# One stretch of a transformer tower cut into image parts of other sizes, around the product-key search

## The edit

The parts ahead of the keys have 2, 4, 4, 4 and 2 images, and the searches between them take 1, 2, 2, 2 and 2 tiles. The parts behind have 4, 4, 4, 2 and 2. Norm, gates, experts, catch-up and the attention phase take an image range in place of a group number, and the attention's first steps allow for two images. A `before_keys` of two images has 11 beats, an `after_keys` of two has 6.

```diff
-    def left(self, groups):
-
-        return 2 * -(-groups * GT // UNIT) - self.given
-
-
-def catch_up(nc, tag, keys, groups):
+    def left(self, images):
+
+        return 2 * -(-images * N // UNIT) - self.given
+
+
+def catch_up(nc, tag, keys, images):
...
-def norm_group(nc, tag, src, dst, c, ones, eps_col, keys, low=None, eps=1e-5):
-
-    W = GT // 2
+def norm_group(nc, tag, src, dst, images, ones, eps_col, keys, low=None, eps=1e-5):
+
+    lo, W = images[0] * N, len(images) * N // 2
     with phase(nc, tag, "mean", "centered", "squared", "var", "std", "rstd", "normed") as (s, sb, ps):
...
-            make(0)
-            score(0)
-            make(1)
-            score(1)
-            make(2)
+            for m in range(min(3, I)):
+                make(m)
+                if m < 2:
+                    score(m)
...
-            take_qk(0)
-            take_v(0)
-            take_qk(1)
-            take_v(1)
-            exp(0)
-            take_qk(2)
-            take_v(2)
+            for m in range(min(3, I)):
+                if m == 2:
+                    exp(0)
+                take_qk(m)
+                take_v(m)
+            if I < 3:
+                exp(0)
...
-            rotate(0)
-            shift(0)
-            rotate(1)
-            rotate(2)
+            for m in range(min(3, I)):
+                rotate(m)
+                if m == 0:
+                    shift(0)
...
-            def before_keys(g):
-                images = range(g * GROUP, (g + 1) * GROUP)
-                norm_group(nc, f"a0_ln{g}", h, x, g, ones, eps_col, keys)
+            def before_keys(first, end):
+                g, images = first, range(first, end)
...
-            def after_keys(g):
-                images = range(g * GROUP, (g + 1) * GROUP)
+            def after_keys(first, end):
+                g, images = first, range(first, end)
...
             center_values(nc, "a0_center", wa["a0_wkv"])
             nc.scalar.wait_ge(pads, 4)
             nc.tensor.wait_ge(keys_loaded, 16)
             keys.clear(nc.tensor)
-            before_keys(0)
-            find_keys(0, 2)
-            before_keys(1)
-            find_keys(2, 4)
-            before_keys(2)
-            find_keys(4, 6)
-            before_keys(3)
-            catch_up(nc, "keys_all0", keys, 1)
-            after_keys(0)
-            find_keys(6, 9)
+            before_keys(0, 2)
+            find_keys(0, 1)
+            before_keys(2, 6)
+            find_keys(1, 3)
+            before_keys(6, 10)
+            find_keys(3, 5)
+            before_keys(10, 14)
+            find_keys(5, 7)
+            before_keys(14, 16)
+            catch_up(nc, "keys_to4", keys, 4)
+            after_keys(0, 4)
+            find_keys(7, 9)
             src, dst = bsb("src", list(key.shape), I32), bsb("dst", list(key.shape), I32)
             nc.sync.dma_start(src[:, :], dram["f2_src"].rearrange("(p l) -> p l", p=128)).then_inc(edges, 16)
             nc.sync.dma_start(dst[:, :], dram["f2_dst"].rearrange("(p l) -> p l", p=128)).then_inc(edges, 16)
-            catch_up(nc, "keys_all1", keys, 2)
-            after_keys(1)
+            catch_up(nc, "keys_to8", keys, 8)
+            after_keys(4, 8)
             edge_histogram(nc, "f2_hist", src, dst, edges, digit[:, :], zero[:, :], ident, key, hist, keys)
-            catch_up(nc, "keys_all2", keys, 3)
-            after_keys(2)
-            catch_up(nc, "keys_all3", keys, 4)
-            after_keys(3)
+            catch_up(nc, "keys_to12", keys, 12)
+            after_keys(8, 12)
+            catch_up(nc, "keys_to14", keys, 14)
+            after_keys(12, 14)
+            catch_up(nc, "keys_to16", keys, 16)
+            after_keys(14, 16)
             nc.all_engine_barrier()
             nc.clear_and_free_semaphores([edges, keys_loaded, pads] + keys.signals())
             nc.all_engine_barrier()
```

More of the change, by code:

```diff
@@ L370, in keep @@
             self.nc.scalar.copy(self.held[:, :, :], self.sums[:, :, :]).then_inc(self.kept, 1)
-    def left(self, groups):
-        return 2 * -(-groups * GT // UNIT) - self.given
-def catch_up(nc, tag, keys, groups):
+    def left(self, images):
+        return 2 * -(-images * N // UNIT) - self.given
+def catch_up(nc, tag, keys, images):
     with phase(nc, tag) as (s, sb, ps):
-        count = keys.left(groups)
+        count = keys.left(images)
         @on(nc.tensor)
@@ L398, in norm_group @@
         cent, sq, std, rstd = (sb(n, [2 * D, W]) for n in ("cent", "sq", "std", "rstd"))
-        tok = lambda t, a: t[:, c * GT + a * W:c * GT + (a + 1) * W]
+        tok = lambda t, a: t[:, lo + a * W:lo + (a + 1) * W]
         half = lambda t, a: t[a * D:(a + 1) * D, 0:W]
@@ L433, in _ @@
                 dve.wait_ge(s["normed"], 2)
-                V.tensor_copy(low[:, c * GT:(c + 1) * GT], dst[:, c * GT:(c + 1) * GT])
+                V.tensor_copy(low[:, lo:lo + 2 * W], dst[:, lo:lo + 2 * W])
 def attention_rows(nc, tag, x, h, wqk, wv, wo, ident, images, pads, beats, keys_of, *, heads, hp, scale, bias=None, bo=None, keys=N,
@@ L837, in _, with gates_group @@
                 add(m, m % 2)
-def gates_group(nc, tag, wT, ident, tri, c, x, gw, gb, keys_of):
-    E, I = 4, GROUP
+def gates_group(nc, tag, wT, ident, tri, images, x, gw, gb, keys_of):
+    E, I = 4, len(images)
+    lo, width = images[0] * N, I * N
     with phase(nc, tag, "logits", "chain", "shifted", "exped", "weights", "turned", "saved") as (s, sb, ps):
@@ L854, in _ @@
             for b in range(I):
-                mm = nc.tensor.matmul(logits_ps[:, b, :], x[:, c * GT + b * N:c * GT + (b + 1) * N], gw, start=True, stop=True)
+                mm = nc.tensor.matmul(logits_ps[:, b, :], x[:, lo + b * N:lo + (b + 1) * N], gw, start=True, stop=True)
             mm.then_inc(s["logits"], 1)
@@ L870, in _ @@
             act.wait_ge(s["turned"], 1)
-            nc.scalar.activation(wT[:, c * GT:(c + 1) * GT], wT_ps[:, 0:GT], ACT.Copy).then_inc(s["saved"], 1)
+            nc.scalar.activation(wT[:, lo:lo + width], wT_ps[:, 0:width], ACT.Copy).then_inc(s["saved"], 1)
         @on(nc.vector)
@@ L903, in _, with experts_group @@
             V.tensor_tensor(z[:, :, :], z[:, :, :], wide(st[:, 1, :]), ALU.mult).then_inc(s["weights"], 1)
-def experts_group(nc, tag, x, h, wT, pick, hw, c, keys_of, W1, b1, W2, b2, W3, sb3, eb3):
+def experts_group(nc, tag, x, h, wT, pick, hw, images, keys_of, W1, b1, W2, b2, W3, sb3, eb3):
     M = len(W1)
+    lo, n = images[0] * N, len(images) * N
     with phase(nc, tag, "first", "first_saved", "second", "second_saved", "weight", "weighted", "sum", "added") as (s, sb, ps):
-        h1, h2 = (sb(n, [128, 2, GT]) for n in ("h1", "h2"))
+        h1, h2 = (sb(k, [128, 2, n]) for k in ("h1", "h2"))
         p1 = [ps(f"p1{k}", [128, 512]) for k in range(2)]
@@ L916, in experts_group @@
         n2 = [w.shape[1] for w in W2]
-        mine = lambda t: t[:, c * GT:(c + 1) * GT]
+        mine = lambda t: t[:, lo:lo + n]
         @on(nc.tensor)
@@ L923, in first @@
                     pe.wait_ge(s["first_saved"], m - 1)
-                nc.tensor.matmul(p1[m % 2][0:n1[m], 0:GT], W1[m], mine(x), start=True, stop=True).then_inc(s["first"], 1)
+                nc.tensor.matmul(p1[m % 2][0:n1[m], 0:n], W1[m], mine(x), start=True, stop=True).then_inc(s["first"], 1)
             def last(m):
                 if m == 0:
-                    nc.tensor.matmul(acc[:, 0:GT], eb3, mine(wT), start=True, stop=False)
+                    nc.tensor.matmul(acc[:, 0:n], eb3, mine(wT), start=True, stop=False)
                     pe.wait_ge(s["second_saved"], 1)
@@ L931, in last @@
                     pe.wait_ge(s["weighted"], m)
-                of = hw[:, m % 2, :] if m else h2[0:n2[0], 0, :]
-                mm = nc.tensor.matmul(acc[:, 0:GT], W3[m], of, start=False, stop=(m == M - 1))
+                of = hw[:, m % 2, 0:n] if m else h2[0:n2[0], 0, :]
+                mm = nc.tensor.matmul(acc[:, 0:n], W3[m], of, start=False, stop=(m == M - 1))
                 if m == M - 1:
@@ L943, in _ @@
                     pe.wait_ge(s["second_saved"], m - 1)
-                nc.tensor.matmul(p2[m % 2][0:n2[m], 0:GT], W2[m], h1[0:n1[m], m % 2, :], start=True, stop=True).then_inc(s["second"], 1)
+                nc.tensor.matmul(p2[m % 2][0:n2[m], 0:n], W2[m], h1[0:n1[m], m % 2, :], start=True, stop=True).then_inc(s["second"], 1)
                 if m:
@@ L947, in _ @@
                         pe.wait_ge(s["weighted"], m - 2)
-                    nc.tensor.matmul(pw[m % 2][0:n2[m], 0:GT], pick[:, m - 1, 0:n2[m]], mine(wT), start=True, stop=True).then_inc(s["weight"], 1)
+                    nc.tensor.matmul(pw[m % 2][0:n2[m], 0:n], pick[:, m - 1, 0:n2[m]], mine(wT), start=True, stop=True).then_inc(s["weight"], 1)
                     last(m - 1)
@@ L959, in _ @@
                     act.wait_ge(s["second"], m - 1)
-                nc.scalar.activation(h1[0:n1[m], m % 2, :], p1[m % 2][0:n1[m], 0:GT], ACT.Relu, bias=b1[m]).then_inc(s["first_saved"], 1)
```

(31 more changed lines are left out.)

## The program it belongs to

```python
h = h + linear_attention(norm(h))        # L0
h = h + experts(norm(h))                 # L0: shared MLP and best 2 of 4 experts
h = h + alibi_attention(norm(h))         # L1
x = norm(h)
sim    = einsum(x @ Wq_pk, pk_keys)      # per token, 8 heads, two halves of 64 keys
scores = top16(top16(sim[0]) + top16(sim[1]))     # 16 of 4096 rows per head
k, v   = sum of keys_table / values_table rows, weighted by softmax(scores)
h = h + causal_attention(x @ Wq, k, v) @ Wo       # L1, within each image
h = h + window_attention(norm(h))        # L2
```

## The kernel as it stood

| what | us |
|---|---|
| median of three runs | 2572.17 (2570.57 to 2574.48) |
| profiled execution / its span | 2576.58 / 2574.8 |
| first TensorE instruction of the first `before_keys` | 222.8 |
| first TensorE instruction of the first search | 333.1 |
| indices of tile 0 / tile 1 turned | 377.5 / 412.6 |
| second `before_keys`, first TensorE instruction | 416.3 |
| second search, first TensorE instruction | 528.4 |
| last weighing step of TensorE starts | 1742.4 |
| last `after_keys`, first TensorE instruction | 1747.0 |
| edge counts, which follow, first TensorE instruction | 1851.8 |
| GpSimd busy over the span | 1112.5 (43%) |
| TensorE / VectorE / ScalarE busy | 1397.8 (54%) / 1351.9 (53%) / 698.3 (27%) |

### One profiled run, no edit

How to read it: one execution, slowest core, us unless ns; L and a number is a source line. 1 busy time by engine, 2 the same in 40 slices (tenths; PEclk the granted TensorE clock), 3 DMA queues, 4 the chain that set the end, 5 groups by cost and what they waited for, 6 DMA issues and landing times. The chain is left out here.

```text
span 2574.8 us, 36442 instructions
## 1 busy us (share of the span) xinstructions
PE 1397.8 (54%) x13648; PEld 974.6 (38%) x13648; DVE 1351.9 (53%) x3643; ACT 698.3 (27%) x1398; POOL 1112.5 (43%) x1157
## 2 busy tenths in 40 slices
PE   2766624632661467621444463116497776685588
PEld 1553412421441236410334352005397433363444
DVE  2773376374239224496267542004774778476644
ACT  1542323321232223321230031003100276253322
POOL 3210007777777777777778777770100000000000
PEclk9987556655665565665666665555598589755589
DMA  5300001211221222111211121110000000100000
GB/s 190 132 2 9 1 6 51 53 52 51 53 53 49 54 53 52 51 51 48 86 48 42 47 53 52 52 53 4 1 1 2 0 1 0 41 2 1 1 1 5
DMA packets 42309, 96.60 MB, mean 38 GB/s; under 512 B 20206, under 2 KB 22958, under 8 KB 40729
## 3 DMA queue, kind: packets, MB, share of 16 engines
q0 software_dynamic: 33280, 68.22, 10.1%
q1 hardware_dynamic: 5432, 23.82, 2.5%
q10 hardware_dynamic: 3425, 2.27, 0.3%
HBM read 93.97 MB, written 0.27 MB: 37 GB/s over the span
## 5 line engine op out<-in xcount | busy, mean ns | idle before, releaser
L329 POOL DMA_INDIRECT beside_got<-in_f_table,beside_idxT x1040 | 1045.2, 1005 | 474.2 <-issue 316.6
L355 PE MATMUL beside_sums<-beside_got,beside_spread 128*8 128x128 f32 x2080 | 114.3, 392 | 480.4 <-DMA beside_got<-in_f_table,beside_idxT 480.4
L355 PEld LDWEIGHTS beside_sums<-beside_got,beside_spread 128*8 128x8 f32 x2080 | 70.3, 120 | 511.6 <-issue 494.7
L370 ACT COPY beside_held<-beside_sums 128x512 f32<-128x512 f32 x65 | 38.1, 587 | 584.4 <-PE beside_sums L355 583.7
L642 DVE TENSOR_TENSOR f_z<-f_s,tower_causal 65x520 f32<-65x520 f32 x16 | 11.1, 695 | 237.6 <-PE f_s L503 237.5
L1519 PE MATMUL f_edges_c<-f_edges_hot 128*104 128x260 bf16 x960 | 112.2, 281 | 30.9 <-DVE f_edges_hot L1569 30.7
L1519 PEld LDWEIGHTS f_edges_c<-f_edges_hot 128*104 128x104 bf16 x960 | 110.7, 131 | 32.5 <-DVE f_edges_hot L1569 31.5
L1725 PE MATMUL f_gat_banks<-f_gat_z,f_gat_hp 104*32 104x260 f32 x320 | 78.3, 401 | 19.0 <-DVE f_gat_z L1815 19.0
L190 POOL MEMSET f_top_tri<- 65x16 f32 (+1 forms) x2 | 0.3, 128 | 195.3 <-POOLq L2266 185.5
L124 POOL MEMSET f_ln_eps<- 128x1 f32 x3 | 0.3, 98 | 183.1 <-POOLq L2434 87.0
L346 PE MATMUL beside_sums<-tower_ident,beside_held 128*128 128x128 f32 x260 | 62.2, 384 | 24.5 <-ACT beside_held L370 24.4
(11 more groups left out here) (520 smaller groups left out, 3686.1 us busy)
## 6 DMA issues: line engine op xcount, KB each, us to landing
beside_got<-in_f_table,beside_idxT POOLq DMA_INDIRECT x1040
images<-in_x SPq DMA_DIRECT2D x8, 2048.0 KB
w_f_w<-in_f_w SPq DMA_DIRECT2D x1, 1536.0 KB
beside_src<-in_f_src SPq DMA_DIRECT2D x1, 1024.0 KB
beside_dst<-in_f_dst SPq DMA_DIRECT2D x1, 1024.0 KB
w_tok_wv<-in_tok_wv SPq DMA_DIRECT2D x1, 512.0 KB
w_a_wkv<-in_a_wkv ACTq DMA_DIRECT2D x1, 512.0 KB
w_f_keys<-in_f_keys ACTq DMA_DIRECT2D x1, 512.0 KB, 3.3
```

Source lines behind the costliest of these rows:

```text
L329: pool.indirect_dma_start(out=self.got[:, n % RING * UNIT + k, :], out_offset=None, in_=self.table, in_offset=bass.IndirectOffsetOnAxis(ap ...
L355: mm = self.nc.tensor.matmul(self.sums[at:at + 8, k // 4, :], self.spread[:, (n * UNIT + k) % (SLOTS * TP), :], self.got[:, n % RING * UNI ...
L370: self.nc.scalar.copy(self.held[:, :, :], self.sums[:, :, :]).then_inc(self.kept, 1)
```

## Measured

Change in run time: -0.63%.

The changed kernel takes 2555.02 us (median of 4 runs, 2553.47 to 2557.54) against 2571.37 us of the kernel before (4 runs, 2568.71 to 2574.48). The ratio is 0.9937, with a 95% interval of 0.992 to 0.9954: 0.6% faster, 16 us.

What follows compares the result with a forecast made beforehand. The prediction took GpSimd's unbroken line of 1040 gathers to bound the kernel. It summed 2572 - 35 (start) + 42 (break) - 20 (end) - 3 (faster gathers) to 2556 us, with 2540 to 2571 in 8 of 10 cases.

Steps and rivals of the forecast that it cites:

- What bounds the kernel: From first product keys to last table row, GpSimd's 1040 gathers bound; only line start, unbrokenness and work behind count.
- The start: Before the first keys, two images in place of four save 17, 7 and 11 us; gathers start 35 us earlier.
- The break: Between tiles 0 and 1, GpSimd stands still about 42 us; tile 1 comes 185 to 190 us after tile 0.
- The end: In the last part, behind the last gather, two images fewer take about 20 us off, at 4.5 us per attention image.
- Faster gathers: In the gather line, the search for tile 1 no longer slows running gathers: 3 us less.
- The way to the other side: At tile 1, a break of 65 us or more, later tiles late too: about 2582 us; slower was given 0.08.

Runs made afterwards that it cites:

- front half alone: Only the change's parts ahead of the keys and searches, four parts of four images behind, against the kernel before: 2578.28 us, ratio 1.0024.
- back half alone: Only the change's parts behind the keys (4, 4, 4, 2, 2 images), front of the kernel before, against that kernel: 2547.52 us, ratio 0.9912.

## Looking back

### Why the prediction was right in the time, and where its terms were off

The main cause of the measured 16 us is that only two images, in place of four, are left to do when the last gather has landed. With that half of the change alone the kernel took 2547.5 us, 0.88% under the kernel before. The other half, the smaller first part, started the gathers 35 to 41 us earlier and paid it all back in one break of GpSimd (45.6 us): alone it took 2578.3 us, 0.24% over the kernel before. Point by point:

- **What bounds the kernel.** The prediction said that the line of 1040 gathers sets the time, so that its start, its breaks and what runs behind it are all that counts. This held in all kernels: without its break the line was 1360.9 us long before, 1362.6 in the change, 1359.9 with the front half alone, 1361.8 with the back half alone and 1362.4 where four beats were left free, while TensorE's and VectorE's work was cut and placed in five ways.
- **The start, forecast 35 us earlier.** Measured: 40.7. Of these 2.1 come from stages that the change doesn't touch (TensorE's first instruction of the first part is at 220.8 and not 222.8 us), and 38.6 from the part and its search: 18.3 in the linear attention (forecast 17), 9.7 in the row attention (forecast 7), 10.6 in experts, norms and search (forecast 11). Part of this is scatter of one trace: with the back half alone, where the front is that of the kernel before, the line started at 374.9 us, and against that kernel the start is 36.7 us earlier. The first part and search had a mean granted clock of 0.62 there and of 0.58 in the kernel before.
- **The break, forecast 42 us.** Measured: 43.75. The chain was forecast as 160 us of part and search plus 25 to 30 us of beats that wait for gathers just begun, against 145 us of gathers of tile 0. Measured: 189.6 us from turning tile 0 to turning tile 1, with waits of 16.67, 0.31, 8.39 and 3.94 us at beats (places where TensorE stops for a unit's gathers), 29.3 in all. The split is shown by a run in which the first four beats of the part behind tile 0 were left free and their units weighed later: 158.8 us, a break of 12.74, and 29.6 us less time for the kernel. So of the 44 us of standing still, 31 were a matter of where the beats stand and 13 of how long part and search are.
- **The end, forecast 20 us less.** Between the two traces it is 26.6 (109.4 to 82.8 us from the last weighing to the edge counts), but by the times of the back half alone 22.6, with 17 to 29 open. The step took an image of attention at the spacing of the last two images, 4.5 us. The phases of the two traces say otherwise: the first attention with its rows from the table went from 36.0 to 22.9 us and the windowed one from 35.0 to 23.3, so 6.6 and 5.9 us an image. With four images TensorE makes and scores the third and makes the fourth ahead of the first turn, which comes 16.1 us into the phase; with two it comes at 12.9 us. The spacing at the end misses that, and the longer step between the first two images (5.5 us). The granted clock was 0.50 over the tail in both traces, the lower level; where it was 0.60, with the front half alone, the same four images took 102.9 us, which is 20.1 over the tail of the change. So the term is short by up to 6.6 us. No trace has a tail of two images at the higher clock (0.50 to 0.52 in three traces).
- **Faster gathers, forecast 3 us less.** The effect came where it was named and not in the sum. Without a search beside them the 116 gathers of tile 0 took 144.9 us from first to last start, against 147.7. But the line without its break got 1.7 us longer, not shorter, so later gathers gave it back; two kernels with the same front differ by 2.7 us in that length (1362.6, and 1359.9 with the front half alone), so no total of this size can be told from the traces.
- **The way to the other side** that was named, a break of 65 us or more with later tiles late too, did not come: GpSimd waited for indices twice in all, at the start and at tile 1.

The forecast of 2556 us against 2555 measured is thus closer than its terms, and the match to 1 us is in part luck. The traces' own sum, -40.7 + 43.75 + 1.7 - 26.6, is -22 and fits the two profiled executions (23 us apart), while the medians are 16 apart: the profiled execution of the kernel before took 5.2 us more than its median. With the start taken against the back half alone and the tail against the front half alone, kernels that share these stages with the kernel before, the sum is -36.7 + 43.75 + 0.8 - 20.1 = -12. The measured 16 lies between; that the clock of the first part and of the tail makes the difference fits the rows (0.58 and 0.62, 0.50 and 0.60), but no run held the clock fixed.

The 16 gathers of a unit must also land: the last gather starts at 1744.45 us and the weighing of its unit at 1747.03, so 2.6 us from start to use, of which 0.94 is GpSimd's issue. The Trainium skill, page "DMA: Bandwidth & Descriptors", section "Anatomy of one DMA — SWDGE (gpsimd) path", puts the fixed cost of such a DMA at about 2.0 us. The 2.6 us of this trace are of that size; they also hold TensorE's start, and no row splits them.

### What to carry to other kernels

- Where one engine's steady line sets the time, a first piece made smaller starts the line earlier only if the piece lasts until the next one is there. Here 116 gathers last 146 us and the next tile took 190; compare the two before counting the earlier start as gain. Look at the far end too, where less work behind the last item was worth 23 us by itself: the back half alone (2547.5 us) beats the whole change (2555.0).
- A fixed place in a program at which an engine takes over another's results is a wait as soon as the producer is younger than the schedule assumed. Leaving the first four such places free, so that weighing began behind the first landings, gave 30 us with the same work. So when a change shifts a producer against its consumers, walk through the consumers' places with the new times.
- The marginal cost of one more item in a pipelined phase is not the spacing of its last two items; two phases of different length, where the trace has them, say more (here 6 us and not 4.5).
- Compare traces by stage with the granted clock beside each. Here the same 474 matmuls of one stage took 84.3 us busy at 0.58 and 76.9 at 0.62, which moved the stage's end by 4 us, a quarter of the effect in question.

### What the runs showed of the hardware

GpSimd's issue of a gather is steady at 0.94 us with 0.30 between, but not beside every kind of VectorE work. First the search for tile 1 in the kernel before, in the timelines of VectorE and GpSimd:

```profile
403.89 2.29 DVE L1142 TENSOR_TENSOR f_keys_hit<-f_keys_part,beside_count 116x4096 bf16<-116x4096 bf16 x1
406.22 2.29 DVE L1144 TENSOR_TENSOR f_keys_hit<-f_keys_hit,f_keys_wide 116x4096 bf16<-116x4096 bf16 x1
```

```profile
404.65 2.35 POOL L329 DMA_INDIRECT beside_got<-in_f_table,beside_idxT  x1 [0.30 <-issue]
407.31 2.02 POOL L329 DMA_INDIRECT beside_got<-in_f_table,beside_idxT  x1 [0.30 <-issue]
```

TensorE and ScalarE do nothing there (from 378.2 to 412.6 and from 402.6 to 413.2), so VectorE is the only engine whose work lies beside these two long gathers. In GpSimd's timeline of the same kernel at the edge histogram, where VectorE compares bf16 rows of 1518 and 1472 elements:

```profile
1403.04 1.39 POOL L329 DMA_INDIRECT beside_got<-in_f_table,beside_idxT  x1 [0.30 <-issue]
1404.73 0.94 POOL L329 DMA_INDIRECT beside_got<-in_f_table,beside_idxT  x1 [0.30 <-issue]
```

```profile
1413.96 0.95 DVE L1235 TENSOR_TENSOR f_hist_hot_hi<-f_hist_digits,f_hist_digit_of 128x1518 bf16<-128x1518 bf16 x1 [9.51 <-PE f_hist_p L1188]
```

VectorE stood still from 1404.45 to 1413.96, and the gathers that start in between take 0.94 us again; from 1416.03 on they take 1.39.

During the histogram 79 gathers went out in 120 us (1.52 us each) in the kernel before and in the changed one alike, against 1.25 us each in the second part ahead of the keys (90 in 112 us). The part of the line that can be put down to this stage, 79 times 0.27, is 21 us, and the change left it as it was. Both inputs of each of these TENSOR_TENSOR operations are in SBUF. The Trainium skill, page "SBUF — State Buffer", section "Who interferes with whom", says that a VectorE instruction with two SBUF inputs contends with a GpSimd instruction that reads SBUF; the longer gathers here agree with that, though no run took the comparisons away to show it. The longest gathers of that stretch, 2.0 to 2.7 us, run beside VectorE's operations on 2048 float32 columns, of 1.2 to 2.3 us.
